# Values and later queries projected beside the first max scores of an attention

**Trace summary.** The page is one execution under the profiler, slowest core; times in us unless marked ns, Lnnn a source line. Parts: engine busy times, 40 slices in busy tenths (PEclk is TensorE's granted clock), DMA queues, the critical chain, the costliest instruction groups (busy, mean ns, idle before and its releaser), DMA issues.

```text
span 7411.6 us, 121340 instructions
## 1 busy us (share of the span) xinstructions
PE 7002.8 (94%) x47488; PEld 2443.1 (33%) x47488; DVE 6213.9 (84%) x11861; ACT 4699.4 (63%) x5759; POOL 222.3 (3%) x89
## 2 busy tenths in 40 slices
PE   6999899999899989999989998999999999899998
PEld 3222362222422236222232224622233222462222
DVE  7999649996799954999679995499967999549996
ACT  2777535777377753577737775357773777436776
POOL 1000000000000000000000000000000000000000
PEclk8999998999799999899989999989998999998999
DMA  5000012000400001100040000210004000020100
GB/s 153 18 18 1 1 34 70 18 18 13 126 18 18 1 1 53 51 18 18 13 126 18 18 1 1 68 36 18 18 13 126 18 18 1 1 87 17 25 12 24
DMA packets 182802, 242.90 MB, mean 33 GB/s; under 512 B 15041, under 2 KB 160449, under 8 KB 182209
## 3 DMA queue, kind: packets, MB, share of 16 engines
q1 hardware_dynamic: 182208, 234.91, 11.5%
HBM read 124.75 MB, written 109.05 MB: 32 GB/s over the span
## 4 chain that ended last, share of the span: by engine, by line
DVE 74%; PE 19%; ACT 3%; issue 3%; DMA 0%; DVEq 0%; SPq 0%; ACTq 0%
DVE pmax L838 67%; PE ps L1114 4%; PE ps L1123 3%; PE ps L1381 3%; ACT work L565 2%; PE ps L1205 2%; PE ps L1148 1%; PE ps L1236 1%; PE ps L1320 1%; PE ps L1301 1%; PE ps L1178 1%; PE ps L1225 1%; DVE st_words L976 1%; DVE mparts L816 1%; DVE mrow L830 1%
## 5 line engine op out<-in xcount | busy, mean ns | idle before, releaser
L838 DVE TENSOR_REDUCE pmax<-ps 128x1 f32<-128x512 f32 x8192 | 5083.7, 683 | 45.7 <-DVE mrow L830 18.9
L565 ACT ACTIVATE work<-ps 128x1024 f32<-128x1024 f32 x4096 | 3995.8, 1021 | 1552.7 <-PE ps L1205 1540.7
L1205 PE MATMUL ps<-work,k 64*128 64x512 bf16 (+1 forms) x16384 | 3194.6, 380 | 6.5 <-ACT work L565 0.6
L1225 PE MATMUL ps<-k,work 64*128 64x512 bf16 x8192 | 2990.6, 401 | 74.0 <-DVE pmax L838 72.0
L1236 PE MATMUL ps<-work 128*32 128x512 f32 x16384 | 2181.9, 605 | 4.8 <-ACT work L565 4.8
L1205 PEld LDWEIGHTS ps<-work,k 64*128 64x128 bf16 (+1 forms) x16384 | 964.2, 94 | 2095.5 <-ACT work L565 1584.0
L1225 PEld LDWEIGHTS ps<-k,work 64*128 64x128 bf16 x8192 | 768.4, 94 | 1476.9 <-DVE pmax L838 1240.4
L1236 PEld LDWEIGHTS ps<-work 128*32 128x32 f32 x16384 | 322.3, 108 | 508.7 <-issue 496.5
L856 DVE RECIPROCAL rden<-ps 128x16 f32<-128x16 f32 x128 | 32.4, 253 | 466.8 <-PE ps L1301 464.9
L774 DVE CAST work<-ps 128x512 bf16<-128x512 f32 x192 | 127.3, 687 | 207.9 <-PE ps L1150 111.5
L1123 PE MATMUL ps<-work,wfc 128*128 128x512 f32 x512 | 223.2, 594 | 10.0 <-ACT work L501 10.0
(11 more groups left out here) (142 smaller groups left out, 3471.4 us busy)
## 6 DMA issues: line engine op xcount, KB each, us to landing
k_lead<-work SPq DMA_DIRECT2D x128, 256.0 KB, 3.0
q_lead<-work SPq DMA_DIRECT2D x128, 256.0 KB, 3.1
k<-k_lead SPq DMA_DIRECT2D x48, 512.0 KB, 6.7
work<-q_lead SPq DMA_DIRECT2D x48, 512.0 KB, 11.8
k_rest<-work SPq DMA_DIRECT2D x64, 256.0 KB, 3.4
q_rest<-work SPq DMA_DIRECT2D x64, 256.0 KB, 2.8
k<-k_rest SPq DMA_DIRECT2D x48, 256.0 KB, 7.7
work<-q_rest SPq DMA_DIRECT2D x48, 256.0 KB, 12.9
```

Source lines behind the costliest of these rows:

```text
L565: act.activation(prob[:, g % 2, 2 * half:2 * half + 2, :], ps[:, E_BANK + 2 * half:E_BANK + 2 * half + 2, :], ACT.Exp)\
L838: ve.tensor_reduce(pmax[:, at:at + 1], ps[:, bank, :], AX.X, ALU.max).then_inc(max_free, 1)
L1205: return pe.matmul(ps[:, E_BANK + 2 * (h % LOW) + h // LOW, :], k6[rows, at_k:at_k + P], q6[rows, at_q:at_q + CH], start=not rest, stop=bo ...
L1225: pe.matmul(ps[:, bank, :], q6[lead_rows(h), at_q:at_q + P], k6[lead_rows(h), at_k:at_k + CH], start=True, stop=True).then_inc(max_ready, 1)
```

**Old kernel.**

| what | before |
|---|---|
| time, median of 3 | 7419.95 us (7417.31 to 7423.43) |
| the profiled execution: its time, its span | 7413.89 us, 7411.6 us |
| busy, share of the span | PE 94%, DVE 84%, ACT 63%, POOL 3% |
| chain that ended last | DVE 74%, PE 19%, ACT 3%, issue 3% |
| max reductions (L838), 8192 of them | 5083.7 us busy |
| piece "issue" of the chain at the end of an attention (from 821.54 us) | 5.55 us |
| one query tile on TensorE (start to start, from 1101.21 us) | 0.97 us |

**Reference program.**

```python
x = x + 0.5 * ffn(layernorm(x))      # the attention below
x = x + attn(layernorm(x))           # scan over time, then an MLP of width 1024
x = x + 0.5 * ffn(layernorm(x))

def ffn(x):                          # 16 heads of 16, 2048 positions
    q, k, v = heads(x @ Wq.T + bq), heads(x @ Wk.T + bk), heads(x @ Wv.T + bv)
    q = (q / norm(q) + query_embedding) * softplus(temperature)
    h = softmax(q @ k.T / 4) @ v
    gates = ...                      # routed and shared gates from h, top 3 of 15
    return (h * gates.sum(-1)) @ Wp.T + bp
```

**Change tried.** Keys of all four chunks and the queries of chunk 0 are projected first. The values (one tile of 128 positions at a time, 16 of them) and the queries of chunks 1 to 3 (four pieces each, then squares, norm, turn, and the cuts into parts) are spread over 42 steps; a step is two of the first 84 max tiles. For these late queries ScalarE copies both halves of a part. The keys' staging area is doubled, with semaphores for each of its two turns. SyncE stores and loads all keys and the first queries, then the late queries as they are cut, and after these come the next group's operands, as before.

```diff
+K_BANK, Q_BANK = (4, 2, 4, 6), (2, 4, 4, 4)
+Q_STEPS, Q_JOBS = 12, 4
...
+        STEPS = (NT + 4 * LEAD) // 2
+
+        def q_step(c):
+
+            return Q_STEPS * (c - 1)
+
+        def value_of(step):
+
+            turn, at = divmod(step, Q_STEPS)
+            t = (Q_STEPS - Q_JOBS - 1) * turn + at - Q_JOBS
+            return t if Q_JOBS <= at < Q_STEPS - 1 and t < KT else None
...
+                for c in range(2, C):
+                    store_k_lead(c)
+                    load_k_rest(c - 1)
+                    store_k_rest(c)
+                    load_k_lead(c)
+                load_k_rest(C - 1)
+                for c in range(1, C):
+                    store_q_lead(c)
+                    store_q_rest(c)
                     if c == 1:
-                        load_q_lead(0, 1, first_in)
-                        load_q_rest(0, 1, rest_in)
-                    store_k_lead(c)
...
+                        load_q_lead(1, 2, q_in[1])
+                        load_q_rest(1, 2, q_more_in)
+                load_q_lead(2, C, q_more_in)
+                load_q_rest(2, C, q_more_in)
                 for x in "kq":
                     for kt in range(KIN):
-                        sp.wait_ge(lead_stored[x][kt], LEAD_OUT * C)
-                        sp.wait_ge(rest_stored[x][kt], REST_OUT * C)
+                        for c in (C - 2, C - 1):
+                            wait_stored(sp, x, kt, c)
                 load_operands(1)
...
+                for step in range(STEPS):
+                    if step == 2:
+                        part("k", 3, 1)
+                    if step == 4:
+                        part("k", 3, 2)
+                    for c in range(1, C):
+                        for a in range(2):
+                            if step == q_step(c) + 2 * a + 1:
+                                square(c, a)
+                        if step == q_step(c) + 6:
+                            norm_guess(c)
+                        for i in range(TRIPLE):
+                            if step == q_step(c) + 12 + 2 * i:
+                                part("q", c, i)
+                                part("q", c, i, 1)
+                    t = value_of(step)
+                    if t is not None:
+                        value(t)
...
+                def beside(step):
+
+                    if step == 2:
+                        part("k", 3, 1)
+                    if step == 4:
+                        part("k", 3, 2)
+                    for c in range(1, C):
+                        for a in range(2):
+                            if step == q_step(c) + 3 + 2 * a:
+                                square_sums(c, a)
+                            if step == q_step(c) + 8 + a:
+                                scaled(c, a)
+                        if step == q_step(c) + 7:
+                            norm(c)
...
+                    if tile % 2 == 1 and n * NT + tile < 2 * STEPS:
+                        beside((n * NT + tile) // 2)
...
+                for j in range(TPC):
+                    query(0, j)
+                keys(0)
+                turn_next(1)
+                leave("k", 0, 0)
+                turned_queries(0)
+                leave("k", 0, 1)
+                keys(1)
+                leave("q", 0, 0)
+                turn_next(2)
+                leave("k", 1, 0)
+                leave("q", 0, 1)
+                keys(2)
+                leave("k", 1, 1)
+                turn_next(3)
+                leave("k", 2, 0)
+                keys(3)
+                leave("k", 2, 1)
+
+                def beside(step):
+
+                    if step == 1:
+                        leave("k", 3, 0)
+                    if step == 3:
+                        leave("k", 3, 1)
+                    for c in range(1, C):
+                        at = step - q_step(c)
+                        if 0 <= at < Q_JOBS:
+                            query(c, at)
+                        if at == 11:
+                            turned_queries(c)
+                        for i in range(2):
+                            if at == 13 + 2 * i:
+                                leave("q", c, i)
+                    t = value_of(step)
+                    if t is not None:
+                        value(t)
...
                 for e in range(RING_PRO):
-                    if e == NT // C * (C - 1):
-                        pe.wait_ge(k_last_in, PAIR_IN)
-                    if e == NT:
-                        pe.wait_ge(q_more_in, 2 * PAIR_IN)
-                        pe.wait_ge(ops_loaded, GROUP_IN)
+                    n, tile = ring(e)
+                    if n == 0 and tile is not None and tile % (NT // C) == 0:
+                        pe.wait_ge(k_in[tile // (NT // C)], PAIR_IN)
+                    if n == 1 and tile == 0:
+                        pe.wait_ge(q_in[1], PAIR_IN)
                     element(e)
+                    if tile is not None and tile % 2 == 1:
+                        beside((n * NT + tile) // 2)
+                pe.wait_ge(v_copied, KT)
+                pe.wait_ge(q_late[2], 2 * (C - 1))
```

More of the change, by code:

```diff
@@ L177, in build @@
         v_all = v_words[:, 0:VW].rearrange("p (t h e) -> p t h e", h=H, e=VE)
-        ksb = sb("ksb", [P, 2, CH])
+        PARTS_W = KIN * 3 * CH // 2
+        stage_words = sb("stage_words", [P, PARTS_W])
+        ksb = stage_words[:, 0:2 * CH].rearrange("p (a t) -> p a t", a=2)
         st_words = sb("st_words", [P, 2 * KIN * (CH + 1)])
@@ L183, in build @@
         xn = region(4).rearrange("p (t d) -> p t d", d=D)
-        PARTS_W = KIN * 3 * CH // 2
         tmp = region(3, 2 * PARTS_W)
-        kst = tmp[:, 0:PARTS_W].bitcast(BF16).rearrange("p (a r t) -> p a r t", a=KIN, r=3)
+        kst = [words.bitcast(BF16).rearrange("p (a r t) -> p a r t", a=KIN, r=3)
+               for words in (tmp[:, 0:PARTS_W], stage_words[:, :])]
         qst = tmp[:, PARTS_W:2 * PARTS_W].bitcast(BF16).rearrange("p (a r t) -> p a r t", a=KIN, r=3)
@@ L234, in build @@
         v_copied, v_ready, q_ss = sem("v_copied"), sem("v_ready"), sem("q_ss")
-        lead_stored = {x: [sem(f"{x}_lead_stored{kt}") for kt in range(KIN)] for x in "kq"}
-        rest_stored = {x: [sem(f"{x}_rest_stored{kt}") for kt in range(KIN)] for x in "kq"}
+        lead_stored, rest_stored = (
+            {x: [[sem(f"{x}_{name}_stored{kt}{turn}") for turn in range(2)] for kt in range(KIN)] for x in "kq"}
+            for name in ("lead", "rest"))
         part_act = {x: [sem(f"{x}_act_part{i}") for i in range(TRIPLE)] for x in "kq"}
         part_dve = {x: [sem(f"{x}_dve_part{i}") for i in range(TRIPLE)] for x in "kq"}
+        q_late = [sem(f"q_late{i}") for i in range(TRIPLE)]
         left = {x: [sem(f"{x}_left{i}") for i in range(2)] for x in "kq"}
@@ L241, in build @@
         q_sq, q_rn, q_done = sem("q_sq"), sem("q_rn"), sem("q_done")
-        ops_loaded, first_in, k_last_in, q_more_in, rest_in = (
-            sem(n) for n in ("ops_loaded", "first_in", "k_last_in", "q_more_in", "rest_in"))
+        ops_loaded, q_more_in, rest_in = (sem(n) for n in ("ops_loaded", "q_more_in", "rest_in"))
+        k_in = [sem(f"k_in{c}") for c in range(C)]
+        q_in = [sem(f"q_in{c}") for c in range(2)]
         qk_ready, exp_done = sem("qk_ready"), sem("exp_done")
@@ L263, in build, with wait_stored @@
         NCONST = 24
+        STEPS = (NT + 4 * LEAD) // 2
[5 more added lines that the diff above has]
+            return t if Q_JOBS <= at < Q_STEPS - 1 and t < KT else None
+        def wait_stored(eng, x, kt, c, lead=True, rest=True):
+            if lead:
+                eng.wait_ge(lead_stored[x][kt][c % 2], LEAD_OUT * (c // 2 + 1))
+            if rest:
+                eng.wait_ge(rest_stored[x][kt][c % 2], REST_OUT * (c // 2 + 1))
         def waited(eng):
@@ L318, in ffn, with k_cut, q_cut @@
             def ffn(b, s, layer):
-                def parts_cut(x, part, c):
-                    sp.wait_ge(part_act[x][part], c + 1)
-                    sp.wait_ge(part_dve[x][part], c + 1)
+                def k_cut(part, c):
+                    sp.wait_ge(part_act["k"][part], c + 1)
+                    sp.wait_ge(part_dve["k"][part], c + 1)
+                def q_cut(part, c):
+                    if c == 0:
+                        sp.wait_ge(part_act["q"][part], 1)
+                        sp.wait_ge(part_dve["q"][part], 1)
+                    else:
+                        sp.wait_ge(q_late[part], 2 * c)
                 def store_k_lead(c):
-                    parts_cut("k", 1, c)
+                    k_cut(1, c)
                     for kt in range(KIN):
@@ L358, in load_k_rest @@
                     load_rows(k6, k_rest, REST, 0, 1, c * CH, (c + 1) * CH, rest_in)
                 def load_q_lead(c0, c1, loaded):
-                    sp.wait_ge(lead_stored["q"][0], LEAD_OUT * c1)
+                    for c in range(c0, c1):
+                        wait_stored(sp, "q", 0, c, rest=False)
```

(216 more changed lines are left out.)

53 lines of the change are left out of this document (22 added, 31 removed).

**Forecast.** VectorE was taken to set the end of an attention. Per attention -36.5 + 18 + 22 + 1.6 = +5 us, times 8 = +40 us: 7460 us, range 7360 to 7545; faster 0.36, within 0.2% 0.14, slower 0.50.

**After the run.** Run time went up by 1.8%.

The changed kernel takes 7555.01 us (median; 7552.83 to 7556.97) against 7418.82 us (four executions; the 7419.95 us above is the median of three of them): ratio 1.0182, interval 1.0165 to 1.0200, so slower by 136 us. The direction was forecast, the size was not: 7555 lies 10 us above the range, and the shift is 3.4 times the +40 us of the central estimate.

A forecast was written before the change was run, and what follows sets the result against it.

The forecast's parts named there:

- The gain at the front: Before an attention's first max: less TensorE work ahead moves the first max from 1138.6 to about 1102 us, -36.5 us.
- The wait for the row: Before the first unit: row of maxima behind query stores and 3.75 MB waits 19 us (second layers), 25 (first), mean 22.
- The objection on record: Only issues, not data ahead, hold the row: wait about 13 us, 4 us gained per attention, about 7370 us; faster 0.36.
- The maxes with their beside work: First max to first unit: 13.9 us of VectorE norms and last keys plus 4 of waits, 18 us more per attention.
- The end of an attention: Fifteen more semaphore clears at 0.1 us each add 1.6 us per attention.
- 1,040 elements: VectorE, which sets the end of an attention, reduces 1,040 elements at 0.598 us each, 38.28 us for 64.

**Why the forecast had the direction right and the size too small.**

**Main cause.** The changed kernel is slower because the row of maxima that the first unit of an attention needs is sent after the last queries are stored, their loads, and the next group's operands. Before, all that was issued some 30 us ahead of the row; now the last queries are cut only as the maxes end. With the row sent ahead of those loads, and nothing else changed, the kernel took 7414.5 us against 7555.0, level with the kernel before (ratio 0.9996, 0.9987 to 1.0006). That place costs 23.7 us per attention in the first of a batch's two attentions (first layers) and 17.9 in the second (second layers), 166 us in all; 26 of them were lost again with the row sent first, as GpSimd's addition of a bias then fell on a small VectorE cast in first layers. The forecast had the step of the row; that it said +40 us and not +136 is the fault of another one, the maxes.

**The gain at the front** was forecast at 36.5 us per attention; the first max came 34.9 us earlier. Right.

**The wait for the row** was forecast at 25 us in first layers and 19 in second ones, 22 in the mean; moving the row showed 23.7 and 17.9, 20.8 in the mean. The step was to read the order in which one engine issues transfers, and the megabytes ahead of the row. Right. The objection on record, that only the issues hold a small transfer and not the data, gave about 13 us. SyncE's issuing of the loads took 8.0 us in the second layer of the first batch (1201.2 to 1209.2) and 17.1 in its first layer (157.1 to 174.2), which is 12.5 in the mean; but the row was also under way for longer, 11.95 us behind the loads against 1.78 ahead of them, and 6.03 against 1.76 in the first layer. Both count, and the objection fell by the second. (The 7370 us that went with it also needs a gain of 6 us per attention; the 4 us given there make 7388.) On ScalarE's queue at the same late place the row still needed 8.49 us there, and 5.66 in the first layer. The Trainium skill's page "DMA: Bandwidth & Descriptors", section "Queues, rings and completion order", says that the SyncE and ScalarE queues are rings on the same 16 engines, and that the write that raises a semaphore lands only after every earlier write of that engine, across its queues. The 8.49 us on the second queue agree with that; plain sharing of the engines by the two queues would give a delay too, and no run tells the two apart.

**The maxes with their beside work** were forecast to take 18 us longer: 13.9 us of VectorE work on norms and keys, and 4 us of waits. This is the term that was mis-sized. With the row out of the way, first max to first unit still takes 76.7 us in first layers (55.1 before) and 85.2 in second ones (50.3 before), 28.3 us more in the mean. In the traces of the first two attentions that time is made up as follows (us, kernel before / row sent first; what overlaps is counted once):

| VectorE, first max to first unit | first layer | second layer |
|---|---|---|
| max reductions (83 / 84) | 49.9 / 52.2 | 49.9 / 52.2 |
| work on late queries and last keys | 0 / 13.3 | 0 / 21.5 |
| casts and copy for the row | 5.4 / 1.0 | 0.9 / 1.0 |
| idle | 0.2 / 9.1 | 0.2 / 8.8 |
| end of its last operation to the first unit | -0.6 / 1.7 | -0.6 / 1.6 |
| sum | 54.9 / 77.2 | 50.4 / 85.1 |

The work itself was forecast well (13.9 against 13.3, of which 1.8 are a stall of one small operation under a shorter GpSimd addition). The missing 10 us are these:

- VectorE's waits were put at 4 us and were 8.7 more than before. In the first attention of the changed kernel the reductions waited 6.4 us for TensorE, which does projections and max scores in turn three banks deep, and the copy of the row 2.1 us more:

```profile
DVE pmax L930 <- PE ps L1375: 6.4, 13, 1.9
DVE mrow L922 <- PE ps L1365: 2.1, 1, 2.1
```

- GpSimd's addition of a bias to the residual, 8.8 us long, now meets VectorE's work on the late queries in second layers, 4.1 us in the mean over all. A VectorE multiplication with both inputs in SBUF took 8.44 us instead of 0.22 and ended with it. With the addition held back until the first products the kernel took 7515.5 us, 39.5 less than 7555.0, and the four second layers showed 8.7 less each between first max and first unit; the forecast had no such term. The Trainium skill's page "SBUF — State Buffer", section "SBUF: two separate sides", says that VectorE and GpSimd share a port pair as an exclusive lock held for a whole instruction, taken by a VectorE operation with two SBUF inputs against a GpSimd operation that reads SBUF. The trace agrees, and by that rule the collision could have been foreseen. The trace of the kernel before showed it too, in a cast of 4.75 us in first layers. In the changed kernel that cast is clear of the addition, which gives 2.2 us of the mean back.
- The reductions take 2.4 us more, as there is one more and single ones take 0.69 us where an unbroken run takes 0.60 each. And the first unit now follows the row, 2.7 us after its issue at 1183.4; before, the row went out 6 us ahead of need. That makes 2.2 us.

Together these come to 10.6 us, with the work itself 0.6 below its forecast. Only GpSimd's part was tried by itself; the others are read from the traces. (The forecast's "1,040 elements" are 1,024 reductions and 16 turns of rows, which changes nothing in its sum.)

**The end of an attention** was forecast 1.6 us longer for fifteen more semaphore clears; 1.8 us were measured between the last exponential and the next stage.

**The sum.** Forecast -36.5 + 18 + 22 + 1.6 = +5 us per attention. Found -34.9 + 28.3 + 20.8 + 2.3 = +16.5. Large terms of opposite sign left a small one, so a 10 us error in one of them tripled the result. The range ended 85 us above the centre, 10.6 us per attention. The error of the maxes, 10.3 us, repeats in all eight attentions and alone took nearly all of it. The errors of the other terms, +1.6, -1.2 and +0.7 us, nearly cancel.

**What the change is worth without its two side effects.** With the row sent first and the addition held back the kernel took 7374.9 us, 0.54% below the kernel before (0.9946, 0.9929 to 0.9962). Of the 35 us per attention gained at the front some 25 go into longer maxes, since VectorE, which sets the pace there, does the norms between its reductions. Some 25 us in all go in first layers, where the addition then falls on a cast for the second row of maxima (5.83 us instead of 0.25); moving the addition clear of that cast wasn't tried. Nor was sending the row ahead of the stores of the last queries too: with the row sent first it was ready at 1176.1 us, the last query part at 1182.2, and the unit began at 1186.1, so by estimate up to 4 us per attention lie there.

**What to carry to other kernels.**

When work is moved later, list what stands behind it in each in-order queue, transfers above all: here a few kilobytes that everything waited for stood behind megabytes that were not yet needed, and moving it ahead of them was worth 140 us. Before small VectorE operations on SBUF are placed beside a bound stage, look at what GpSimd does in it, as a long elementwise operation there can hold each of them until it ends. Where a forecast is a small difference of large terms, the range has to be as wide as the error of the largest, times the repeats.

**What the runs showed of the hardware.**

- A transfer of a few kilobytes was under way for 11.95 us behind 3.75 MB of loads on the same queue, for 8.49 us on the other engine's queue at the same late place, and for 1.78 us where the loads came after it, although 1.5 MB of stores had been issued in the 4 us before it.
- VectorE operations that ran under a GpSimd `tensor_tensor` on SBUF ended with it: `tensor_tensor` 8.44 us instead of 0.22, a cast of 128x8 from SBUF 5.83 us instead of 0.25, and a `tensor_scalar` of 128x64 2.05 us instead of 0.20 under a 2.19 us addition:

```profile
1130.92 2.19 POOL L504 TENSOR_TENSOR work<-work,bv 128x1024 f32<-128x1024 f32 x1 [43.83 <-ACT work L583]
1131.11 2.05 DVE L826 TENSOR_SCALAR newton<-newton 128x64 f32<-128x64 f32 x1
```

  Reductions from PSUM ran on undisturbed: with the row sent first and the addition held back, 36 of them stood in one run from 1182.63 us, 22.47 us or 0.62 each, and the addition lay over the first 8.7 us of it. Such an operation counts as busy in the profile, so the time is seen in the longest duration of a group, not in its idle time.
- TensorE's granted clock, 0.50 while it did max scores alone, was 1.00 with projections between them (1157 to 1175 us), and about 0.50 again while it stood behind VectorE and in the maxes that came after.
